# Leaving the count table uncleared but for one column, with two more checks on the destinations

## Chip, core and metric

The kernel runs on one core of a Trainium2 chip. The metric is the device time in microseconds of the slowest core (here the only one), as a median over runs.

## What is computed

Two graph layers on 3125 nodes with 32 features and 103125 edges. The edges are sorted by destination, and every node has a loop edge to itself.

```python
h = relu(layernorm(x))
# layer 0: messages from h[src], edge_attr_4 and the MLP of edge_attr_8, summed over dst
x = x + self_part(h) + segment_sum(messages(h[src], edge_attr_4, mlp(edge_attr_8)), dst) / 4
h = relu(layernorm(x))
# layer 1: the mean of h[src] over the edges of each destination
msg_sum = segment_sum(h[src], dst)
deg = segment_sum(ones, dst)
x = x + msg_sum / maximum(deg, 1)
```

## The kernel before

**Tiling.** Edges are padded to 808 tiles of 128, in 101 groups of 8 tiles (`GROUPS`, `TG`). For each group, POOL gathers the source rows of `h` from an HBM table with eight indirect DMAs, one per tile (L367), into one of four slots of `h_src`. PE runs the edge MLP and makes the weights (L444, L451); DVE multiplies and forms the terms (L849, L856, L869, L871, L878); PE sums the terms by destination (L474).

**The count table.** Layer 1 needs no second gather: `counts` is a table in SBUF of 128 partitions (lane of the source node), 25 rows (block of the source node) and 3150 columns (destination), and holds how many edges run from a node to a destination. It is 16-bit. At the end, PE multiplies it with the new `h` (L553, 625 matmuls). It is filled during layer 0. For each pair of tiles, PE makes a window of 12 columns (`WT`) that begins at the first destination of the pair. ACT copies the upper 11 columns into the table (`write_counts`, L647) and overwrites what stands there. DVE adds the lowest column (`add_shared`, L887), since the pair before may have written it already.

**The clearing.** Before use, all 25 rows are set to zero, in pieces: rows 0 to 10 by a memset on POOL (L360), rows 11 and 12 by a copy on ACT (L578), rows 13 to 18 by a copy on DVE (L796). Rows 19 to 24 lie under the tensors of the preamble (`early`) and are cleared by two DVE copies, L984 at the head of the loop branch and L928 in the middle of the first group. ACT writes no counts before all five have been reported on the semaphore `rows_cleared`. The zeros come from the tile `zero` (L739).

**The preamble.** SP loads `x` first, then the small weights, then the lists of sources, of destinations and of first destinations (404 KB each), in one queue. DVE runs the layer norm as a chain of dependent steps (L714 to L733, each handed on over `preamble_step`). When it is done, SP stores `h` into the HBM table (L314), and POOL starts its gathers when that store has landed (`h_stored`). POOL's queue has its three iotas and its memset ahead of the gathers. After the layer norm, DVE prepares `lane_table`, `key_table` and `place_table`, and computes six checks on the edge list (L768 to L794). PE adds them up over partitions, and DVE turns the sum into a flag, `dense_sb` (L798). Each engine loads the flag and branches: into the loop with the count table, or into a general path that sums row by row.

**Order and limits between engines.** There is no scheduler. Each engine runs its program as it is written. POOL may gather group g when DVE and ACT have read group g-4 (`hv_sh1_ready`, `scaled_ready`) and SP has loaded the indices of g, which SP does once the terms of group g-4 are finished (`terms_ready`). DVE's product with the edge directions (L826) and ACT's scaling (L635, L638) wait for all eight gathers of their group.

Of the kernel before, what the change touches and what calls it, by code (L numbers as in the profile page):

```python
# [16 lines left out]
F32 = mybir.dt.float32  # L17
# [3 lines left out]
ALU = mybir.AluOpType  # L21
ACT = mybir.ActivationFunctionType
X = mybir.AxisListType.X

P = 128
# [24 lines left out]
POOL_ROWS, ACT_ROWS = 11, 2  # L50
EARLY = 19
EARLY_WORDS = (BLOCKS - EARLY) * ACOLS // 2
INPUTS = 5 * TILES + 4 * NF
# [7 lines left out]
def build(nc, x, src, dst, first, pair_first, sh, rad, w1, w2, w3, bias12, b3, wself, ident, spread, out):  # L61
# [3 lines left out]
    with ctx:  # L65
# [25 lines left out]
        zero = sb("zero", [P, 1], F32)  # L91
        checks = sb("checks", [P, 8], F32)
# [44 lines left out]
        def cleared(first_row, end):  # L137
            return counts[:, first_row:end, :].rearrange("p a b -> p (a b)").bitcast(F32)

# [26 lines left out]
        zero_ready = sem("zero_ready")  # L166
# [55 lines left out]
        rows_cleared = sem("rows_cleared")  # L222
# [131 lines left out]
        def _(pool):  # L354
# [5 lines left out]
            nc.gpsimd.memset(cleared(0, POOL_ROWS), 0.0).then_inc(rows_cleared, 1)  # L360
# [17 lines left out]
            with pool.If(general(pool)):  # L378
                pool.wait_ge(rows_cleared, 3)
                nc.gpsimd.iota(iota_all, pattern=[[1, ACOLS]], base=0, channel_multiplier=0,  # L380
                               allow_small_or_imprecise_dtypes=True).then_inc(iota_all_ready, 1)
                pool.wait_ge(h_stored, 32)
                pool.wait_ge(tile_summed, TILES)

                def regather(g, slot, use, first_step, last):
                    if not first_step:
                        pool.wait_ge(tile_summed, TILES + TG * g - 3 * TG)
                    nc.gpsimd.tensor_copy(idx_sb[:, slot, :], src_all[:, bass.ds(g * TG, TG)]).then_inc(idx_copied, 1)
                    pool.wait_ge(idx_copied, g + 1)
                    pool.sem_inc(gathers_start, 1)  # L390
                    for t in range(TG):
                        nc.gpsimd.indirect_dma_start(
                            rows[:, slot, t, 0:F], None, h_table,
                            bass.IndirectOffsetOnAxis(ap=idx_sb[:, slot, t:t + 1], axis=0)).then_inc(sources_again_landed[slot], 16)
                fetch_groups(pool, regather)

        @block.tensor
        def _(pe):
# [24 lines left out]
            for c in range(BANKS):  # L423
                pe.wait_ge(h_t_copied, c + 1)
                n = min(4, BLOCKS - 4 * c)
                nc.tensor.matmul(ps[0:F, c, 0:n * P], wself_sb[:, :], agg_t[:, c * 512:c * 512 + n * P], start=True, stop=False)
                for k in range(n):
                    m = nc.tensor.matmul(ps[0:F, c, k * P:(k + 1) * P], x_turned[:, 4 * c + k, :], ident_sb,
                                         start=False, stop=(k == n - 1))
                m.then_inc(self_ready, 1)  # L430
                if c == 4:
                    pe.wait_ge(checks_ready, 1)
                    nc.tensor.matmul(ps[0:1, 7, 0:1], checks[:, 6:7], checks[:, 7:8], start=True, stop=True
                                     ).then_inc(verdict_ready, 1)
# [106 lines left out]
            with pe.If(dense(pe)):  # L541
# [3 lines left out]
                for part, (k0, k1) in enumerate(HALVES):  # L545
# [3 lines left out]
                    for b in (*range(BLOCKS - 2), BLOCKS - 1, BLOCKS - 2):  # L549
                        cols = min(P, ACOLS - b * P)  # L550
# [20 lines left out]
        def _(act):  # L571
# [4 lines left out]
            def clear(first_row, end):  # L576
                n = (end - first_row) * ACOLS // 2
                return nc.scalar.copy(cleared(first_row, end), zero[:, :].to_broadcast((P, n)))  # L578

# [14 lines left out]
            act.wait_ge(zero_ready, 1)  # L594
            clear(POOL_ROWS, POOL_ROWS + ACT_ROWS).then_inc(rows_cleared, 1)
# [56 lines left out]
            def step(g, slot, use, first_step, last):  # L652
# [3 lines left out]
                if first_step:  # L656
                    act.wait_ge(rows_cleared, 5)
# [39 lines left out]
        def _(dve):  # L697
# [41 lines left out]
            nc.vector.memset(zero[:, :], 0.0).then_inc(zero_ready, 1)  # L739
            dve.wait_ge(zero_ready, 1)  # L740
# [40 lines left out]
            nc.vector.tensor_reduce(checks[:, 3:4], place_table[:, :, :], X, ALU.min)  # L781
# [8 lines left out]
            for k, (op, bound) in enumerate(((ALU.is_le, WT - 1), (ALU.is_ge, 0), (ALU.is_le, WG - 1), (ALU.is_ge, 0),  # L790
                                             (ALU.is_ge, 1), (ALU.is_le, 0))):
                nc.vector.tensor_scalar(checks[:, k:k + 1], checks[:, k:k + 1], float(bound), None, op)
            link(nc.vector.memset(checks[:, 7:8], 1.0))
            nc.vector.tensor_reduce(checks[:, 6:7], checks[:, 0:6], X, ALU.min).then_inc(checks_ready, 1)  # L794
            n = (EARLY - POOL_ROWS - ACT_ROWS) * ACOLS // 2
            nc.vector.tensor_copy(cleared(POOL_ROWS + ACT_ROWS, EARLY), zero[:, :].to_broadcast((P, n))).then_inc(rows_cleared, 1)  # L796
# [110 lines left out]
            def step(g, slot, use, first_step, last):  # L907
# [72 lines left out]
            with dve.If(dense(dve)):  # L980
# [3 lines left out]
                nc.vector.tensor_copy(early[:, 0:INPUTS], zero[:, :].to_broadcast((P, INPUTS))).then_inc(rows_cleared, 1)  # L984
# [14 lines left out]
            with dve.Else():  # L999
                dve.wait_ge(rows_cleared, 3)  # L1000
# [108 lines left out]
```

## Time and profile before

| | us |
|---|---|
| median of 3 runs | 1132.53 |
| lowest and highest run | 1130.98, 1135.35 |
| the profiled execution, its own time | 1129.24 |
| the span of that execution's profile | 1127.4 |
| first gather starts, last gather starts | 27.55, 1070.7 |
| POOL busy, DVE busy in the span | 813.5, 983.2 |

The profile is one execution. Its time is 3.3 us below the median of the runs, and 1.8 us lie outside its span. A row of the timeline gives the start, the duration, the engine and line, and in brackets how long the engine had been idle and what ended that. PEclk is the granted TensorE clock, where 1.00 is 2.4 GHz and 0.50 is 1.2 GHz.

### The profile page before, as it was taken

Reading aid. Unit: us, or ns where it says so; the run is one execution under the profiler, and the core shown is the slowest. Engines: PE = TensorE matmul, PEld = TensorE weight load, DVE = VectorE, ACT = ScalarE, POOL = GpSimd, SP = SyncE. Lnnn points to the kernel's source line nnn. Section 1 sums busy time; section 2 is a strip of 40 time slices with the busy share of each in tenths; the row PEclk is TensorE's granted clock in tenths of the full one; section 3 lists DMA queues with packets and bytes.
Section 4 is the critical chain, followed back from the end, with each engine's and each line's share of the span. In section 5 each row is a group of like instructions: output and inputs, shape, how many; then the busy total and the mean of one; then the engine's idle time right before and its main releaser. Section 6 shows DMA issues by size and latency. Waiting matters only on the chain.

```text
span 1127.4 us, 26824 instructions
## 1 busy us (share of the span) xinstructions
PE 903.3 (80%) x5791; PEld 429.9 (38%) x5791; DVE 983.2 (87%) x2538; ACT 738.4 (65%) x3059; POOL 813.5 (72%) x816
## 2 busy tenths in 40 slices
PE   2788888888888888888888888877787888878858
PEld 1333333334333433333333333333333333333338
DVE  7989898998889899888889898989889998989854
ACT  4266776676667676676667676777677667766730
POOL 5877777777777777777777777777777777777700
PEclk9879999999999999999999999999999999999978
DMA  4011111111111111111111111111111111111101
GB/s 90 9 18 20 18 19 17 19 18 19 17 18 19 19 17 19 19 19 18 17 19 19 18 17 19 19 19 17 18 19 19 17 19 19 18 17 19 15 4 19
DMA packets 69196, 21.78 MB, mean 19 GB/s; under 512 B 53838, under 2 KB 67168, under 8 KB 69168
## 3 DMA queue, kind: packets, MB, share of 16 engines
q0 software_dynamic: 25856, 13.29, 8.0%
q1 hardware_dynamic: 43312, 8.15, 4.0%
q8 instruction: 13, 0.21, 0.1%
q14 instruction: 15, 0.12, 0.0%
HBM read 20.56 MB, written 0.81 MB: 19 GB/s over the span
## 4 chain that ended last, share of the span: by engine, by line
POOL 55%; issue 28%; DMA 7%; DVE 5%; PE 4%; POOLq 1%; SPq 1%; DVEq 1%; ACT 0%; ACTq 0%
POOL h_src L367 55%; DMA h_src<-h_table,idx_sb 4%; DMA idx_sb<-src 2%; PE ps L553 2%; DVE stat L715 1%; DVE lhs L835 1%; DVE t L869 1%; SPq L292 1%; PE ps L474 1%; DVE hot L814 1%; DMA h_table<-counts 0%; DMA counts<-x 0%; PE ps L464 0%; PE ps L451 0%; POOLq L365 0%
## 5 line engine op out<-in xcount | busy, mean ns | idle before, releaser
L367 POOL DMA_INDIRECT h_src<-h_table,idx_sb x808 | 798.1, 988 | 257.5 <-issue 241.4
L474 PE MATMUL ps<-work,hot 128*40 128x280 f32 x1616 | 234.9, 410 | 89.7 <-DVE packed L902 89.0
L451 PE MATMUL ps<-w_sb,y 64*128 64x256 f32 x1616 | 220.1, 394 | 0.0
L621 ACT ACTIVATE hot<-iota_w,cur 128x40 f32<-128x40 f32 x808 | 200.0, 328 | 0.0
L849 DVE TENSOR_TENSOR work<-ps,lhs 128x768 f32<-128x768 f32 x202 | 192.5, 953 | 3.1 <-PE ps L451 2.9
L856 DVE TENSOR_TENSOR work<-ps,lhs 128x768 f32<-128x768 f32 x202 | 191.3, 947 | 0.0
L638 ACT ACTIVATE lhs<-h_src,sh_sb 128x32 f32<-128x32 f32 x808 | 181.9, 308 | 0.0
L590 ACT ACTIVATE y<-ps,b_sb 128x256 f32<-128x256 f32 x202 | 84.7, 470 | 146.8 <-PE ps L407 146.8
L451 PEld LDWEIGHTS ps<-w_sb,y 64*128 64x128 f32 x1616 | 163.0, 199 | 18.1
L474 PEld LDWEIGHTS ps<-work,hot 128*40 128x40 f32 x1616 | 91.6, 117 | 205.2 <-issue 162.4
L647 ACT CAST counts<-ps 128x275 f32 x404 | 161.0, 399 | 11.7 <-DVE counts L928 7.2
L814 DVE TENSOR_TENSOR hot<-iota_k,key_table 128x1200 f16<-128x1200 f16 x202 | 158.3, 784 | 0.0
L464 PE MATMUL ps<-hot 128*128 128x300 f16 x808 | 145.1, 303 | 6.0 <-ACT shared L650 2.9
L407 PE MATMUL ps<-y,w_sb 128*128 128x512 f32 x202 | 115.0, 652 | 13.0 <-ACT y L585 13.0
L403 PE MATMUL ps<-packed 16*128 16x512 f32 x202 | 116.8, 658 | 6.6 <-DMA packed<-rad 6.6
L464 PEld LDWEIGHTS ps<-hot 128*128 128x128 f16 x808 | 63.7, 99 | 111.0 <-ACT shared L650 71.7
L887 DVE TENSOR_TENSOR counts<-counts,shared 128x25 f16 x404 | 104.5, 259 | 0.6 <-ACT shared L650 0.4
L585 ACT ACTIVATE y<-ps,b_sb 128x512 f32<-128x512 f32 x101 | 69.4, 687 | 52.5 <-PE ps L403 52.4
L635 ACT COPY lhs<-h_src 128x64 f32<-128x64 f32 x101 | 24.6, 244 | 116.8 <-DMA h_src<-h_table,idx_sb 111.4
L482 PE MATMUL ps<-ident_w,agg_sb 128*32 128x40 f32 x202 | 23.7, 199 | 91.1 <-DVE agg_sb L894 91.1
L806 DVE CAST cur<-place_table 128x8 f32 (+1 forms) x101 | 22.9, 226 | 79.7 <-issue 75.9
L814 DVE TENSOR_TENSOR hot<-iota_a,lane_table 128x512 f16<-128x512 f16 x202 | 85.2, 422 | 0.5 <-issue 0.4
(111 smaller groups left out, 861.4 us busy)
## 6 DMA issues: line engine op xcount, KB each, us to landing
h_src<-h_table,idx_sb POOLq DMA_INDIRECT x808
packed<-rad SPq DMA_DIRECT2D x101, 32.0 KB, 1.7
idx_sb<-src SPq DMA_DIRECT2D x101, 4.0 KB
sh_sb<-sh SPq DMA_DIRECT2D x101, 16.0 KB
counts<-src SPq DMA_DIRECT2D x1, 404.0 KB, 3.2
counts<-dst SPq DMA_DIRECT2D x1, 404.0 KB, 3.8
counts<-first SPq DMA_DIRECT2D x1, 404.0 KB, 5.2
h_table<-counts SPq DMA_DIRECT2D x1, 400.0 KB, 4.3
```

The source lines that it names most:

```text
L367: nc.gpsimd.indirect_dma_start(h_src[:, slot, t, :], None, h_table, bass.IndirectOffsetOnAxis(ap=idx_sb[:, slot, t:t + 1], axis=0)).then_i ...
L403: nc.tensor.matmul(mlp_ps, w1_sb, rad_sb[:, slot, :], start=True, stop=True).then_inc(layer1_ready, 1)
L407: nc.tensor.matmul(mlp_ps, w2_sb[:, :], y2[:, slot % 2, :], start=True, stop=True).then_inc(layer2_ready, 1)
L451: m = nc.tensor.matmul(tpw_ps[:, half, t * NTP:(t + 1) * NTP], y2[q, slot % 2, edges:edges + P], w3_sb[q, :], start=False, stop=(k == 1))
L464: m = nc.tensor.matmul(cnt_ps[:, pair % 2, :], oh_a[:, half, t % TH, :], oh_k[:, half, t % TH, :], start=(t % 2 == 0), stop=(t % 2 == 1))
L474: m = nc.tensor.matmul(agg_ps[t % 2 * UPPER:t % 2 * UPPER + WG, :], oh_w[:, t, :], terms[:, t, :], start=(t < 2), stop=(t >= TG - 2))
L621: m = nc.scalar.activation(oh_w[:, t, :], iota_w[:, :], ACT.Abs, scale=-1.0, bias=cur[:, slot % 4, t:t + 1])
L638: m = nc.scalar.activation(lhs[:, slot % 2, t, 0, :], h_src[:, slot, t, :], ACT.Copy, scale=sh_sb[:, slot, t, 0:1])
L647: nc.scalar.copy(counts[:, :, bass.ds(base + 1, WT - 1)], window[:, :, 1:WT]).then_inc(counts_written, 1)
L814: nc.vector.tensor_tensor(to[:, half, :, :].rearrange("p t (m d) -> p t m d", d=2), iota[:, :].rearrange("p (m d) -> p m d", d=2).unsqueez ...
L849: nc.vector.tensor_tensor(prod_s.rearrange("p t (k w u) -> p t k w u", k=3, w=MUL), w[:, :, 0:192].rearrange("p t (k w u) -> p t k w u", k ...
L856: nc.vector.tensor_tensor(vec_terms[:, ts, :, 0:64], w[:, :, 192:256].unsqueeze(2).to_broadcast((P, TH, 3, 64)), lhs_v[:, slot % 2, ts, :] ...
```

## The change

All clearing of whole rows goes: POOL's memset, ACT's copy, DVE's three copies, the tile `zero` and their semaphores. In the first group, DVE now clears column 0 of all rows (25 elements per partition) where the third copy stood, and ACT waits for that (`column_cleared`).

The table is then complete only if every other column is written before it is added to or read. Two new checks test that: the first destinations of neighbouring pairs lie at most 11 apart (`WT - 1`), and the very first destination is 0. A check that the places are not negative is dropped. The result matmuls read 53 columns in the last block and no longer 78, so that none of the unwritten columns past 3125 is read.

```diff
-            nc.gpsimd.memset(cleared(0, POOL_ROWS), 0.0).then_inc(rows_cleared, 1)
             pool.wait_ge(h_stored, 16)
...
-                        cols = min(P, ACOLS - b * P)
+                        cols = min(P, N - b * P)
...
-            act.wait_ge(zero_ready, 1)
-            clear(POOL_ROWS, POOL_ROWS + ACT_ROWS).then_inc(rows_cleared, 1)
             act.wait_ge(x_landed, 32)
...
                 if first_step:
-                    act.wait_ge(rows_cleared, 5)
+                    act.wait_ge(column_cleared, 1)
...
-            nc.vector.memset(zero[:, :], 0.0).then_inc(zero_ready, 1)
-            dve.wait_ge(zero_ready, 1)
...
-            nc.vector.tensor_reduce(checks[:, 3:4], place_table[:, :, :], X, ALU.min)
+            nc.vector.tensor_copy(checks[:, 6:7], first_bc[:, 0:1])
...
+            pair_firsts = paired(first_bc)[:, :, 0:1].rearrange("p a b -> p (a b)")
+            link(nc.vector.tensor_tensor(scratch_f[:, 0:later], pair_firsts[:, 1:], pair_firsts[:, 0:later], ALU.subtract))
+            link(nc.vector.tensor_reduce(checks[:, 3:4], scratch_f[:, 0:later], X, ALU.max))
...
-            n = (EARLY - POOL_ROWS - ACT_ROWS) * ACOLS // 2
-            nc.vector.tensor_copy(cleared(POOL_ROWS + ACT_ROWS, EARLY), zero[:, :].to_broadcast((P, n))).then_inc(rows_cleared, 1)
             dve.wait_ge(verdict_ready, 1)
...
                     dve.wait_ge(self_ready, BANKS)
-                    nc.vector.tensor_copy(early[:, INPUTS:], zero[:, :].to_broadcast((P, EARLY_WORDS - INPUTS))
-                                          ).then_inc(rows_cleared, 1)
-                    dve.wait_ge(rows_cleared, 5)
+                    nc.vector.memset(counts[:, :, 0:1], 0.0).then_inc(column_cleared, 1)
+                    dve.wait_ge(column_cleared, 1)
...
                 dve.wait_ge(h_turned, BANKS)
-                nc.vector.tensor_copy(early[:, 0:INPUTS], zero[:, :].to_broadcast((P, INPUTS))).then_inc(rows_cleared, 1)
                 nc.vector.memset(agg_ps, 0.0).then_inc(aggregate_added, 1)
```

The lines of the changed kernel are numbered 9 to 20 lower. On POOL, between the constants' memsets and the gathers, before:

```order
L356 IOTA iota_a 128x128
L356 IOTA iota_k 128x300
L358 IOTA iota_w 128x40
L360 MEMSET counts 128x17325
L367 DMA h_src<-h_table,idx_sb 128x32 x32
```

and in the changed kernel:

```order
L348 IOTA iota_a 128x128
L348 IOTA iota_k 128x300
L350 IOTA iota_w 128x40
L358 DMA h_src<-h_table,idx_sb 128x32 x32
L268 UNCONDITIONAL_BRANCH
```

The memset of 17325 words per partition is gone, and the first 32 gathers stand right behind the iotas.

On DVE, from the checks on the places up to the flag `dense_sb`, before:

```order
L780 TENSOR_REDUCE checks<-place_table 128x1
L781 TENSOR_REDUCE checks<-place_table 128x1
L782 TENSOR_TENSOR counts<-counts 128x793
L784 TENSOR_REDUCE checks<-counts 128x1
L786 TENSOR_TENSOR counts<-counts 128x806
L788 TENSOR_REDUCE checks<-counts 128x1
L792 TENSOR_SCALAR checks<-checks 128x1 x6
L793 MEMSET checks 128x1
L794 TENSOR_REDUCE checks<-checks 128x1
L796 COPY counts<-zero 128x9450
L798 TENSOR_SCALAR dense_sb<-ps 1x1
```

and in the changed kernel:

```order
L762 TENSOR_REDUCE checks<-place_table 128x1
L763 CAST checks<-counts 128x1
L764 TENSOR_TENSOR counts<-counts 128x793
L766 TENSOR_REDUCE checks<-counts 128x1
L768 TENSOR_TENSOR counts<-counts 128x806
L770 TENSOR_REDUCE checks<-counts 128x1
L773 TENSOR_TENSOR counts<-counts 128x403
L774 TENSOR_REDUCE checks<-counts 128x1
L777 TENSOR_SCALAR checks<-checks 128x1 x7
L778 MEMSET checks 128x1
L779 TENSOR_REDUCE checks<-checks 128x1
L781 TENSOR_SCALAR dense_sb<-ps 1x1
```

One reduce over `place_table` became a copy of one element. A subtraction and a reduce over 403 elements were added, the single-element comparisons are seven, and the copy of 9450 words is gone.

On DVE, from the branch to the first group, before:

```order
L265 TENSOR_LOAD dense_sb
L980 COMPARE_AND_BRANCH
L984 COPY counts<-zero 128x7240
L985 MEMSET ps 128x280
L806 CAST cur<-place_table 128x8
L814 TENSOR_TENSOR hot<-iota_a,lane_table 128x512
L814 TENSOR_TENSOR hot<-iota_k,key_table 128x1200
L826 TENSOR_TENSOR hv_sh<-h_src,sh_sb 128x192
```

and in the changed kernel:

```order
L257 TENSOR_LOAD dense_sb
L962 COMPARE_AND_BRANCH
L966 MEMSET ps 128x280
L789 CAST cur<-place_table 128x8
L797 TENSOR_TENSOR hot<-iota_a,lane_table 128x512
L797 TENSOR_TENSOR hot<-iota_k,key_table 128x1200
L809 TENSOR_TENSOR hv_sh<-h_src,sh_sb 128x192
```

The copy of 7240 words ahead of the first group is gone; the rest keeps its order.

## Rows read from the trace of the kernel before

**Rows 1.** Page, part 1: busy us, share of the span and instructions of each engine
```profile
PE 903.3 (80%) x5791; PEld 429.9 (38%) x5791; DVE 983.2 (87%) x2538; ACT 738.4 (65%) x3059; POOL 813.5 (72%) x816
```

**Rows 2.** Line L367: duration ns min/median/max, idle before it, who waited for it
```profile
L367 POOL DMA_INDIRECT h_src<-h_table,idx_sb x808: 940/944/5709, 27.5 to 1070.7; - x162
...
  issue: 241.4, 792
...
  ACT lhs L635: 111.4, 84
```

**Rows 3.** Timeline, 0 to 25 us: start us, us, engine line op out<-in
```profile
1.48 14.53 POOL L360 MEMSET counts<- 128x17325 f32 x1
...
6.52 9.52 DVE L715 TENSOR_SCALAR stat<-stat 128x25 f32<-128x25 f32 x1
...
19.15 0.18 DVE L719 TENSOR_SCALAR stat<-stat 128x25 f32<-128x25 f32 x1
...
20.92 1.39 DVE L733 SCALAR_TENSOR_TENSOR counts<-counts,stat 128x200 f32<-128x200 f32 x4
...
22.33 0.38 SPq L314 DMA_DIRECT2D h_table<-counts  x1
```

**Rows 4.** Timeline, 33 to 58 us, same columns: checks, clears, start of the loop
```profile
33.75 0.98 DVE L781 TENSOR_REDUCE checks<-place_table 128x1 f32<-128x808 f16 x1
...
36.67 1.00 DVE L786 TENSOR_TENSOR counts<-counts 128x806 f32<-128x806 int32 x1
...
39.31 5.08 DVE L796 COPY counts<-zero 128x9450 f32<-128x9450 f32 x1
...
44.30 0.14 DVE L798 TENSOR_SCALAR dense_sb<-ps 1x1 int32<-1x1 f32 x1
...
45.27 0.61 PE L444 MATMUL ps<-b_rows,ones_bf 64*128 64x512 bf16 x2 [3.01 <-DVE dense_sb L798]
...
45.79 3.93 DVE L984 COPY counts<-zero 128x7240 f32<-128x7240 f32 x1 [1.35 <-issue]
...
56.05 1.31 DVE L928 COPY counts<-zero 128x2210 f32<-128x2210 f32 x1
```

**Rows 5.** Timeline of POOL alone, 20 to 60 us, same columns
```profile
27.55 1.10 POOL L367 DMA_INDIRECT h_src<-h_table,idx_sb  x1 [11.54 <-DMA h_table<-counts]
...
36.74 1.75 POOL L367 DMA_INDIRECT h_src<-h_table,idx_sb  x1 [0.31 <-issue]
38.79 5.71 POOL L367 DMA_INDIRECT h_src<-h_table,idx_sb  x1 [0.30 <-issue]
...
46.06 4.48 POOL L367 DMA_INDIRECT h_src<-h_table,idx_sb  x1 [0.30 <-issue]
...
55.96 1.51 POOL L367 DMA_INDIRECT h_src<-h_table,idx_sb  x1 [0.30 <-issue]
```

**Rows 6.** Windows of line L367: stretch, its us, POOL busy (count), PEclk, DMA share, GB/s
```profile
79.90:1070.60 990.70, 754.50 (x775) 0.98 0.12 18
612.20:692.70 80.50, 61.06 (x64) 1.00 0.12 18
774.70:815.90 41.20, 31.52 (x32) 1.00 0.11 18
```

**Rows 7.** Windows: us, PE, PEld, DVE, ACT, POOL busy (count), PEclk, DMA share, GB/s
```profile
14.00:15.00 1.00, 0.00 (x0) 0.00 (x0) 1.00 (x1) 0.00 (x0) 1.00 (x1) 1.00 0.50 150
15.00:16.00 1.00, 0.00 (x0) 0.00 (x0) 1.00 (x1) 0.00 (x0) 1.00 (x1) 1.00 0.04 8
23.00:24.00 1.00, 0.72 (x1) 0.00 (x0) 0.90 (x5) 0.25 (x1) 0.00 (x0) 1.00 0.61 99
```

**Rows 8.** Timeline of DVE, terms of groups 0 and 1 finished
```profile
62.85 0.26 DVE L878 TENSOR_TENSOR work<-t,sh_sb 128x96 f32<-128x96 f32 x1
...
75.39 0.24 DVE L878 TENSOR_TENSOR work<-t,sh_sb 128x96 f32<-128x96 f32 x1
```

**Rows 9.** Windows, the columns of rows 7
```profile
64.00:68.00 4.00, 4.00 (x12) 1.59 (x12) 3.92 (x10) 2.07 (x10) 3.08 (x4) 0.50 0.16 26
```

More of the change, by code:

```diff
@@ L49 @@
 LOW = 2048.0
-POOL_ROWS, ACT_ROWS = 11, 2
 EARLY = 19
-EARLY_WORDS = (BLOCKS - EARLY) * ACOLS // 2
-INPUTS = 5 * TILES + 4 * NF
 EPS = 1e-5
@@ L90, in build @@
         stat = sb("stat", [P, 4, BLOCKS], F32)
-        zero = sb("zero", [P, 1], F32)
-        checks = sb("checks", [P, 8], F32)
+        checks = sb("checks", [P, 10], F32)
         dense_sb = sb("dense_sb", [1, 1], I32)
@@ L135, in own @@
             return early[:, lead[0] - n:lead[0]]
-        def cleared(first_row, end):
-            return counts[:, first_row:end, :].rearrange("p a b -> p (a b)").bitcast(F32)
         def nodes(flat):
@@ L165, in build @@
         x_landed = sem("x_landed")
-        zero_ready = sem("zero_ready")
         x_turned_ready = sem("x_turned_ready")
@@ L221, in build @@
         dense_ready = sem("dense_ready")
-        rows_cleared = sem("rows_cleared")
+        column_cleared = sem("column_cleared")
         layer0_done = sem("layer0_done")
@@ L432, in _ @@
                     pe.wait_ge(checks_ready, 1)
-                    nc.tensor.matmul(ps[0:1, 7, 0:1], checks[:, 6:7], checks[:, 7:8], start=True, stop=True
+                    nc.tensor.matmul(ps[0:1, 7, 0:1], checks[:, 7:8], checks[:, 8:9], start=True, stop=True
                                      ).then_inc(verdict_ready, 1)
@@ L574, in root @@
                 nc.scalar.activation(stat[:, 1, :], stat[:, 3, :], ACT.Sqrt).then_inc(root_ready, 1)
-            def clear(first_row, end):
-                n = (end - first_row) * ACOLS // 2
-                return nc.scalar.copy(cleared(first_row, end), zero[:, :].to_broadcast((P, n)))
             def silu1(g, slot, first_step):
@@ L789, in _ @@
                                          X, ALU.max))
-            for k, (op, bound) in enumerate(((ALU.is_le, WT - 1), (ALU.is_ge, 0), (ALU.is_le, WG - 1), (ALU.is_ge, 0),
-                                             (ALU.is_ge, 1), (ALU.is_le, 0))):
+            pair_firsts = paired(first_bc)[:, :, 0:1].rearrange("p a b -> p (a b)")
+            link(nc.vector.tensor_tensor(scratch_f[:, 0:later], pair_firsts[:, 1:], pair_firsts[:, 0:later], ALU.subtract))
+            link(nc.vector.tensor_reduce(checks[:, 3:4], scratch_f[:, 0:later], X, ALU.max))
+            for k, (op, bound) in enumerate(((ALU.is_le, WT - 1), (ALU.is_ge, 0), (ALU.is_le, WG - 1), (ALU.is_le, WT - 1),
+                                             (ALU.is_ge, 1), (ALU.is_le, 0), (ALU.is_le, 0))):
                 nc.vector.tensor_scalar(checks[:, k:k + 1], checks[:, k:k + 1], float(bound), None, op)
-            link(nc.vector.memset(checks[:, 7:8], 1.0))
-            nc.vector.tensor_reduce(checks[:, 6:7], checks[:, 0:6], X, ALU.min).then_inc(checks_ready, 1)
-            n = (EARLY - POOL_ROWS - ACT_ROWS) * ACOLS // 2
-            nc.vector.tensor_copy(cleared(POOL_ROWS + ACT_ROWS, EARLY), zero[:, :].to_broadcast((P, n))).then_inc(rows_cleared, 1)
+            link(nc.vector.memset(checks[:, 8:9], 1.0))
+            nc.vector.tensor_reduce(checks[:, 7:8], checks[:, 0:7], X, ALU.min).then_inc(checks_ready, 1)
             dve.wait_ge(verdict_ready, 1)
@@ L999, in _ @@
             with dve.Else():
-                dve.wait_ge(rows_cleared, 3)
                 vector_times_direction(0, 0, 1, True)
```

1 line of the change is left out of this document (removed).

## Prediction, made before the changed kernel had run

> **What bounds the kernel now.** The first view is the page's busy time. DVE is busy for 87% of the span and POOL for 72% [rows 1], which points at DVE. The second view, that of the gathers' line, says otherwise. A gather takes 944 ns in the median, and after nearly every one (792 of 808) POOL is idle for about 0.30 us that only its own issue accounts for [rows 2]. So a gather occupies POOL for 0.944 + 0.305 = 1.25 us, and 8 x 1.25 = 10.0 us is the least that a group can take. The windows on that line show what it does take: 775 gathers in 990.7 us, which is 1.278 us each or 10.23 us a group [rows 6]. POOL never pauses longer in the loop. ACT, which reads the gathered rows, waited for them in 84 of 101 groups [rows 2]. POOL's queue of gathers therefore sets the time from its first gather at 27.55 us [rows 5] to its last at about 1070.7 us. The end then follows in some 56 us that the change hardly touches.
>
> Two things matter for an edit in the preamble: when the first gather can start, and which gathers take longer than 944 ns.
>
> The timeline of the preamble answers both. POOL's memset runs from 1.48 to 16.01 us. The DVE step L715, on 25 elements per partition, starts at 6.52 and ends at 16.04, while its twin L719 takes 0.18 us [rows 3]. It ends 0.03 us after the memset. The layer norm, the store of h and the first gather all stand behind it. The same happens the other way round. The gather that starts at 38.79 takes 5.71 us and ends at 44.50, and DVE's copy L796 ends at 44.39. The gather at 46.06 takes 4.48 us and ends at 50.54, and the copy L984 ends at 49.72 [rows 4, 5]. DVE's plain copies and POOL's work shut each other out.
>
> The Trainium skill (SBUF — State Buffer, section "Who interferes with whom") has this as a rule: VectorE and GpSimd share one pair of SBUF ports, held for a whole instruction, and copies, casts and tensor_scalar on VectorE can take it. The trace agrees at these three places.
>
> **The change, part by part.** The sum is made for the chain of POOL.
>
> 1. POOL's memset goes. L715 should take 0.18 us instead of 9.52, so everything behind it, up to the store of h, comes 9.3 us earlier. Nothing else is late there: ACT, for the root, and SP's queue both stand idle by the earlier time already. This is the largest term: **-9.3**.
>
> 2. The store of h meets other transfers. It is issued at 22.33 now, and its data begin to flow between 23 and 24 us (99 GB/s in that microsecond) [rows 3, 7]. Moved by 9.3 us, that is about 14. The three edge lists still move 150 GB/s from 14 to 15 and are finished in the next microsecond [rows 7]. If both flow side by side the cost is 0. If the whole store waits until 15.3 and all the same startup is paid again, it is 2.3. I take the wait of one queue for the tail of the lists, **+0.9**.
>
> 3. DVE's three copies go. The gathers beside them took 5.71, 4.48 and 1.51 us [rows 5] instead of 0.94: 4.77 + 3.54 + 0.57 = 8.9, **-8.9**. Of the 3.5, the 0.8 us between the copy's end and the gather's end belong to the first casts and compares of the loop, which stay and will meet some gather. I give half back, **+0.4** (bounds 0 and 0.8).
>
> 4. The checks. DVE loses one reduce over 808 elements, 0.90 us from start to start [rows 4]. It gains a subtraction and a reduce over 403 elements, each half of a row like L786 (1.00 us) [rows 4], and two operations on single elements (under 0.1 us each). The net is about +0.3 us on DVE, off POOL's chain. The subtraction reads two SBUF tensors, though, and gathers that overlap such steps are stretched: the one at 36.74 took 1.75 us, 0.8 more than the median, and overlaps L786 [rows 4, 5]. Half of the length is half of that effect at most, and nothing if no gather is then at work. I take **+0.3** (bounds 0 and 0.8).
>
> The Trainium skill, on the same page and in the same section, infers that a tensor_tensor leaves GpSimd's descriptor generation alone, since it takes only the read side of the pair. By that, item 4 would cost nothing on POOL and the sum would be 0.3 larger; the row at 36.74 speaks against it.
>
> 5. ACT's copy of rows 11 and 12 ended before x had landed, and ACT waits for nothing less. Cost and gain 0. The memset of one column on DVE (25 elements) is under 0.1 us. The 53 columns instead of 78 touch 25 of the 625 last matmuls, in weights and not in the length that streams; 0, and at best a few tenths.
>
> Sum: -9.3 + 0.9 - 8.9 + 0.4 + 0.3 = **-16.6 us**.
>
> **Does POOL stay the last one?** DVE has to start its loop at least as much earlier. Its flag step L798 waits behind the copy L796, which ends at 44.39, though the checks are finished at 39.31 [rows 4]. In the changed kernel they end at 39.3 - 9.3 + 0.3 = 30.3, the flag stands near 30.8, and after the 1.35 us of branching [rows 4] the loop starts near 32.2. Now it starts at 49.7 (end of L984), so DVE gains 17.5 us. PE gains less: its first loop matmul is at 45.27, of which 3.0 us were the wait for the flag [rows 4], and the work ahead of it moves only by 9.3. It starts near 34.1, 11.2 us earlier. DVE's first products then wait for PE, and group 0 moves by some 14 us instead of 17. That is inside the slack. POOL's gathers of group 4 start at about 63 in the new time, 16.6 before 80 [rows 6]. They need the terms of group 0, now done at 63.1 [rows 8] and then near 49, plus a few microseconds for the load of the indices. About 10 us stay in hand.
>
> **Against the measured times.** The profiled execution took 1129.24 us with a span of 1127.4. The sum makes that a span of 1110.8 and a time of 1112.6. The median of the runs is 3.3 us above the profiled one, so the median forecast is 1132.5 - 16.6 = **1115.9 us**. A measurement of this kernel can tell about 0.5%, or 5.7 us, from no change.
>
> **The rivals.**
>
> *Another pitch of the gathers.* The loop's pitch depends on how many gathers meet a DVE step that holds them up. Eight groups in a row ran at 10.06 us and four at 10.30 [rows 6]. A changed start can lock DVE and POOL in either phase. Over 97 groups that is (10.30 - 10.23) x 97 = +7 or (10.06 - 10.23) x 97 = -16, so 1123 or 1100. For it: both occur in one execution. Against it: that they alternate, which averages out. 7% for the slow one, 4% for the fast one.
>
> *PE's start decides.* If the loop were paced by PE from its first matmul, only its 11.2 us would be gained: 1121.3. Against it: PE is idle for more than 10% of a group in the loop (8.9 us busy of 10.2, from 903.3 over 101 groups) and ACT waits for POOL. 5%.
>
> *L715 waited for something else.* Then the 9.3 stay and only the copies' 8.2 to 8.9 are gained, 1124. The coincidence within 0.03 us speaks against it. 3%.
>
> *Slower than before: TensorE stays at 1.2 GHz.* After the wait for the flag, PE ran at a granted 0.50 [rows 9], and one group then took 12.5 us (terms of group 0 to those of group 1) [rows 8], 2.3 more than POOL's pace. If the earlier start of PE meets more small waits and the clock stays low, POOL is free of it for about 10 / 2.3 = 4 groups. After that each group costs 2.3, and the gain of 16.6 is gone after 7 more. From about 11 groups in a row on, the kernel is slower, and with 13 it takes 1115.9 + 9 x 2.3 = 1137. Against it: from 80 us on the granted clock is 0.98 in the mean [rows 6]. 3%.
>
> *The change doesn't do what it says.* The stricter checks could turn the flag to 0, and the general path, which sweeps 3150 columns for each of 808 tiles twice, would take well over a millisecond more. From the seeded inputs, the first destinations of neighbouring pairs lie at most 9 apart (limit 11) and the first one is 0. So under 1%.
>
> **How the numbers follow.** The forecast has 77%, with its own range of 1111 to 1121: the bounds of items 2 to 4 give -0.9 to +2.3, and the pitch and the spread of runs (1131.0 to 1135.4) some 3 more either way. The range of 8 in 10 must leave the fast pitch and the slower case out and take in most of the rest: 1108 to 1123. Faster by over 0.5% means below 1126.9. It holds for the forecast, the pitches, PE's start and the lone copies, less a share where two of these meet: 92%. Within 0.5%: 5%. Slower: 3%.
>
> **What would show it.** In the profile after: L715's successor at about 0.2 us, the first gather at 18 to 19 us, no gather of 4 us or more, DVE's loop from 32 to 33 us, the last gather near 1054 and some 56 us behind it. Wrong would be: a first gather after 21 (the store or something new holds it), DVE never waiting for gathers (POOL isn't the bound), or a mean pitch outside 10.15 to 10.3 us, which would move the time by more than all the small terms together.

## The result

The changed kernel took 1113.54 us in the median of four runs (1111.94 to 1115.56), the kernel before 1131.76 beside it. The ratio is 0.984, with a 95% interval of 0.980 to 0.988. Two later series gave 0.9842 (0.9823 to 0.9860) and 0.9853 (0.9833 to 0.9872). The forecast was 1115.9 us; the change won 18.2 us where 16.6 were forecast. In the two later series, with seven and eight runs of the kernel before beside them, it won 17.2 and 17.3; the first series had four, spread over 8 us. The profiled execution took 1111.94 us with a span of 1110.1 (forecast 1112.6 and 1110.8).

The page's busy row of the changed kernel, beside [rows 1]:

```profile
PE 900.5 (81%) x5791; PEld 426.2 (38%) x5791; DVE 963.8 (87%) x2538; ACT 734.8 (66%) x3058; POOL 792.0 (71%) x815
```

The view of the gathers' line, now L358, beside [rows 2]. The longest gather is 1.77 us and no longer 5.71, and ACT still waits for the gathers in 73 groups:

```profile
L358 POOL DMA_INDIRECT h_src<-h_table,idx_sb x808: 940/944/1772, 18.7 to 1054.8; - x162
...
  issue: 241.7, 793
...
  ACT lhs L619: 92.2, 73
```

The timeline of the changed kernel, all engines (start us, us, engine line op), beside [rows 3, 4]:

```profile
6.49 0.18 DVE L699 TENSOR_SCALAR stat<-stat 128x25 f32<-128x25 f32 x1
...
11.54 1.38 DVE L717 SCALAR_TENSOR_TENSOR counts<-counts,stat 128x200 f32<-128x200 f32 x4
...
28.56 0.58 DVE L773 TENSOR_TENSOR counts<-counts 128x403 f32<-128x403 int32 x1
...
30.34 0.16 DVE L779 TENSOR_REDUCE checks<-checks 128x1 f32<-128x7 f32 x1
...
30.78 0.15 DVE L781 TENSOR_SCALAR dense_sb<-ps 1x1 int32<-1x1 f32 x1 [0.28 <-PE ps L423]
...
32.37 0.29 DVE L966 MEMSET ps<- 128x280 f32 x1 [1.45 <-issue]
...
34.39 0.39 PE L434 MATMUL ps<-b_rows,ones_bf 64*128 64x512 bf16 x2 [1.02 <-ACT packed L596]
...
38.74 0.08 DVE L911 MEMSET counts<- 128x25 f16 x1
```

L699 is the old L715. It takes 0.18 us and no longer 9.52. The last steps of the layer norm (L717) start at 11.54 instead of 20.92. The checks end at 30.50 (L779), the flag L781 follows at 30.78 (it stood at 44.30), DVE's loop starts at 32.37 (L966), and PE's at 34.39 (L434, it was 45.27).

The timeline of POOL alone, beside [rows 5]:

```profile
18.67 1.09 POOL L358 DMA_INDIRECT h_src<-h_table,idx_sb  x1 [17.14 <-DMA h_table<-counts]
...
26.57 1.74 POOL L358 DMA_INDIRECT h_src<-h_table,idx_sb  x1 [0.30 <-issue]
28.62 1.33 POOL L358 DMA_INDIRECT h_src<-h_table,idx_sb  x1 [0.30 <-issue]
30.26 0.94 POOL L358 DMA_INDIRECT h_src<-h_table,idx_sb  x1 [0.30 <-issue]
...
32.76 1.06 POOL L358 DMA_INDIRECT h_src<-h_table,idx_sb  x1 [0.30 <-issue]
...
35.37 1.47 POOL L358 DMA_INDIRECT h_src<-h_table,idx_sb  x1 [0.30 <-issue]
```

The first gather starts at 18.67 us, 8.9 earlier. The windows on the gathers' line, beside [rows 6], hold the same 775 gathers, from group 4 on:

```profile
62.30:1054.70 992.40, 756.24 (x775) 0.98 0.12 18
```

Those 775 take 992.4 us and took 990.7 before. The ledger of the profiled executions, on POOL's chain (starts of gathers read from the timeline of POOL):

| | before | after | difference | forecast |
|---|---|---|---|---|
| start of the first gather | 27.55 | 18.67 | -8.9 | -8.4 |
| from there to the first gather of group 4 | 52.43 | 43.67 | -8.8 | -8.2 |
| from there to the last gather (1070.66, 1054.78) | 990.68 | 992.44 | +1.8 | 0 |
| from there to the end of the span | 56.74 | 55.32 | -1.4 | 0 |
| span | 1127.4 | 1110.1 | -17.3 | -16.6 |

Up to group 4 the change won 17.6 us (17.7 and 17.3 in the two later profiles of the changed kernel), 1.0 more than forecast. The last two parts, +1.8 and -1.4, were forecast as 0 and nearly cancel. That the total comes so close is in part luck.

### The profile page after: what moved, and what is told of

It is laid out like the page before. It is cut to its first block, busy times and chain, and to the rows that moved or that the text cites. A ratio compares the mean times of both kernels' runs of the same rounds, so it can differ in the third digit from the quotient of the medians.

```text
span 1110.1 us, 26822 instructions
## 1 busy us (share of the span) xinstructions
PE 900.5 (81%) x5791; PEld 426.2 (38%) x5791; DVE 963.8 (87%) x2538; ACT 734.8 (66%) x3058; POOL 792.0 (71%) x815
## 4 chain that ended last, share of the span: by engine, by line
POOL 45%; issue 27%; DVE 10%; DMA 8%; PE 6%; DVEq 2%; SPq 1%; POOLq 1%; ACT 1%; ACTq 0%
POOL h_src L358 45%; DMA h_src<-h_table,idx_sb 4%; DMA idx_sb<-src 3%; PE ps L543 2%; DVE hot L797 1%; PE ps L464 1%; DVE t L852 1%; DVE work L832 1%; DVE counts L870 1%; DVE lhs L818 1%; DVE work L839 1%; DVEq L250 1%; SPq L284 1%; PE ps L441 1%; PE ps L393 1%
## 5 line engine op out<-in xcount | busy, mean ns | idle before, releaser
L358 POOL DMA_INDIRECT h_src<-h_table,idx_sb x808 | 791.1, 979 | 263.1 <-issue 241.7
L464 PE MATMUL ps<-work,hot 128*40 128x280 f32 x1616 | 238.0, 415 | 85.9 <-DVE packed L885 85.2
L441 PE MATMUL ps<-w_sb,y 64*128 64x256 f32 x1616 | 215.6, 388 | 0.0
L832 DVE TENSOR_TENSOR work<-ps,lhs 128x768 f32<-128x768 f32 x202 | 192.4, 953 | 4.1 <-PE ps L441 3.9
L839 DVE TENSOR_TENSOR work<-ps,lhs 128x768 f32<-128x768 f32 x202 | 191.2, 947 | 0.0
L441 PEld LDWEIGHTS ps<-w_sb,y 64*128 64x128 f32 x1616 | 159.8, 195 | 16.9
L797 DVE TENSOR_TENSOR hot<-iota_k,key_table 128x1200 f16<-128x1200 f16 x202 | 158.3, 783 | 0.0
L454 PEld LDWEIGHTS ps<-hot 128*128 128x128 f16 x808 | 63.2, 99 | 109.1 <-ACT shared L634 64.0
L870 DVE TENSOR_TENSOR counts<-counts,shared 128x25 f16 x404 | 104.2, 258 | 0.6 <-ACT shared L634 0.4
L619 ACT COPY lhs<-h_src 128x64 f32<-128x64 f32 x101 | 24.6, 244 | 104.4 <-DMA h_src<-h_table,idx_sb 92.2
L797 DVE TENSOR_TENSOR hot<-iota_a,lane_table 128x512 f16<-128x512 f16 x202 | 85.5, 423 | 0.5 <-issue 0.4
```

Of the source, the lines that this page charges most:

```text
L358: nc.gpsimd.indirect_dma_start(h_src[:, slot, t, :], None, h_table, bass.IndirectOffsetOnAxis(ap=idx_sb[:, slot, t:t + 1], axis=0)).then_i ...
L441: m = nc.tensor.matmul(tpw_ps[:, half, t * NTP:(t + 1) * NTP], y2[q, slot % 2, edges:edges + P], w3_sb[q, :], start=False, stop=(k == 1))
L454: m = nc.tensor.matmul(cnt_ps[:, pair % 2, :], oh_a[:, half, t % TH, :], oh_k[:, half, t % TH, :], start=(t % 2 == 0), stop=(t % 2 == 1))
L464: m = nc.tensor.matmul(agg_ps[t % 2 * UPPER:t % 2 * UPPER + WG, :], oh_w[:, t, :], terms[:, t, :], start=(t < 2), stop=(t >= TG - 2))
L797: nc.vector.tensor_tensor(to[:, half, :, :].rearrange("p t (m d) -> p t m d", d=2), iota[:, :].rearrange("p (m d) -> p m d", d=2).unsqueez ...
L832: nc.vector.tensor_tensor(prod_s.rearrange("p t (k w u) -> p t k w u", k=3, w=MUL), w[:, :, 0:192].rearrange("p t (k w u) -> p t k w u", k ...
```

## The experiments

All are edits of the changed kernel. The unedited kernel's median was 1112.47 us beside the runs with the whole memset, the copies and the reduces of the same length, and 1113.00 (range 1111.22 to 1114.89) beside the last two. The other four had no unedited kernel beside them; for them ratios to the kernel before are compared, and its own are 0.9842, 0.9842 and 0.9853.

> The changed kernel without an edit, as the common base of the runs beside it. Expected: 1113.5 us in the median, 18 us below the kernel before; first gather at 18.7 us, last at about 1055 us. Every theory expects the same.

Measured: 1112.47 us (1110.85 to 1113.89). The first gather starts at 19.27 us, the last at 1054.4.

**POOL's memset alone.**

```diff
+            nc.gpsimd.memset(cleared(0, 11), 0.0).then_inc(rows_cleared, 1)
             pool.wait_ge(h_stored, 16)
...
+                    dve.wait_ge(rows_cleared, 1)
                     nc.vector.memset(counts[:, :, 0:1], 0.0).then_inc(column_cleared, 1)
```

> POOL's memset of rows 0 to 10 is put back into the changed kernel, all else stays. Theory (the memset shuts out the DVE step behind the first reduce of the layer norm): that step takes 9.5 us instead of 0.18, the first gather moves from 18.7 to 27.5 us, and the time rises by 8.9 us. Rival (that step waited for something else in the kernel before): it stays at 0.2 us and the time stays within 1 us.

Measured: 1121.85 us, 9.4 more than the 1112.47 of the unedited kernel. The timeline of that kernel (L706 is the old L715), and its first gather:

```profile
1.48 14.53 POOL L356 MEMSET counts<- 128x17325 f32 x1
...
6.52 9.53 DVE L706 TENSOR_SCALAR stat<-stat 128x25 f32<-128x25 f32 x1
...
27.53 1.10 POOL L363 DMA_INDIRECT h_src<-h_table,idx_sb  x1 [11.53 <-DMA h_table<-counts]
```

The small step again ends when the memset does, 16.05 against 16.01 us. The first gather of group 4 is at 72.1 us against 62.3, and the last at 1064.7 against 1054.4, so the time goes before the loop. It goes in two parts: the first gather is 8.3 us later (27.53 against 19.27), and from there to group 4 POOL needs 1.6 us more (44.6 against 43.0), since DVE's checks and first steps stretch its gathers by 4.6 us instead of 3.1. The 9.4 us are thus not the 9.3 of the small step alone. The store of h takes 1.0 us less to land here (4.3 us against 5.3), and the stretched gathers more than make up for that.

The same memset, cut to three rows:

```diff
+            nc.gpsimd.memset(cleared(0, 3), 0.0).then_inc(rows_cleared, 1)
```

> POOL's memset is put back into the changed kernel for rows 0 to 2 only (4725 words, 3/11 of 14.5 us = about 4 us, from 1.5 to 5.5 us). Theory (only a memset that is still running when the small DVE step comes at 6.5 us holds it up): the step takes 0.18 us, first gather at 18.7 to 19.3 us, time within 1 us of the changed kernel. Rival (any memset on POOL in the preamble costs in proportion): 3/11 of 9.4, so 2.6 us more.

Measured: 1113.23 us, a ratio of 0.9842 (0.9811 to 0.9874), the unedited kernel's own. The timeline:

```profile
1.47 4.03 POOL L356 MEMSET counts<- 128x4725 f32 x1
...
6.48 0.18 DVE L706 TENSOR_SCALAR stat<-stat 128x25 f32<-128x25 f32 x1
```

The memset ends at 5.50 us, before the small step comes, and nothing is lost. The long memset is still running at 6.5 us and costs all of its rest.

**DVE's three copies alone.**

```diff
+            nc.vector.tensor_copy(cleared(13, EARLY), zero[:, :].to_broadcast((P, (EARLY - 13) * ACOLS // 2))).then_inc(rows_cleared, 1)
             dve.wait_ge(verdict_ready, 1)
...
+                    nc.vector.tensor_copy(early[:, INPUTS:], zero[:, :].to_broadcast((P, EARLY_WORDS - INPUTS))).then_inc(rows_cleared, 1)
...
+                nc.vector.tensor_copy(early[:, 0:INPUTS], zero[:, :].to_broadcast((P, INPUTS))).then_inc(rows_cleared, 1)
```

> DVE's three clearing copies are put back into the changed kernel at their old places, POOL and ACT clear nothing. Theory (they stop the gathers that lie beside them): first gather stays at 18.7 us; gathers of about 5.7, 4.5 and 1.5 us appear; the start of group 4's gathers moves from 62.3 to about 70.5, and the time rises by 8.2 to 8.8 us. Rival (DVE's own later start is what costs): about the same time, so this run alone doesn't separate them; the run with reduces does.

Measured: 1122.27 us (1119.58 to 1124.78), 9.8 more, where 8.2 to 8.8 were expected. The profiled execution has its first gather at 19.2 us and group 4's first at 70.8, 8.6 later than without the copies. The timeline, copies and gathers:

```profile
30.67 5.35 POOL L365 DMA_INDIRECT h_src<-h_table,idx_sb  x1 [0.30 <-issue]
...
30.83 5.08 DVE L791 COPY counts<-zero 128x9450 f32<-128x9450 f32 x1
...
36.33 0.94 POOL L365 DMA_INDIRECT h_src<-h_table,idx_sb  x1 [0.30 <-issue]
...
36.87 4.15 DVE L980 COPY counts<-zero 128x7240 f32<-128x7240 f32 x1 [0.92 <-DVE dense_sb L793]
...
37.58 4.26 POOL L365 DMA_INDIRECT h_src<-h_table,idx_sb  x1 [0.30 <-issue]
```

The gather of 30.67 begins before the copy and ends at 36.02, 0.11 us after it. The gather of 37.58 begins inside a copy that ends at 41.02, and ends at 41.84, 0.82 us after it. The gather of 36.33 was 0.54 us old when that copy began, and it was not held.

Put back one at a time, memset and copies cost 9.4 + 9.8 = 19.2 us, 2 more than the change won in that series. The 1.6 us of stretched gathers in the run with the memset are most of this; the four runs with the copies spread over 5 us, and the rest is not explained.

**The same time on DVE without copies.** Ten reduces stand at the three places, with results that nothing uses:

```diff
+            nc.vector.tensor_reduce(checks[:, 9:10], place_table[:, :, :], X, ALU.max).then_inc(rows_cleared, 1)
+            dve.wait_ge(rows_cleared, 1)
...
```

> Ten reduces over place_table (0.9 us each, five, four and one of them) stand on DVE where the three copies stood, so DVE's loop starts as late as with the copies, about 9 us later than in the changed kernel. Their results are not used. Theory (POOL's chain bounds, and a reduce leaves POOL alone): no gather is stretched by them, group 4's gathers start at 62 to 63 us, and the time rises by 0 to 1 us. Rival (DVE's start sets the time): it rises by 9 us, as with the copies.

Measured: 1114.98 us (1112.54 to 1117.82), 2.5 more than the unedited kernel where 0 to 1 were expected, with overlapping intervals of the ratios (0.9840 to 0.9876 and 0.9823 to 0.9860). The timeline, with the cast that opens the loop and group 4's first gather:

```profile
30.98 0.98 DVE L781 TENSOR_REDUCE checks<-place_table 128x1 f32<-128x808 f16 x1
...
32.06 0.94 POOL L359 DMA_INDIRECT h_src<-h_table,idx_sb  x1 [0.30 <-issue]
...
33.31 0.94 POOL L359 DMA_INDIRECT h_src<-h_table,idx_sb  x1 [0.30 <-issue]
...
41.60 0.16 DVE L800 CAST cur<-place_table 128x8 f32<-128x8 f16 x1
...
63.23 0.94 POOL L359 DMA_INDIRECT h_src<-h_table,idx_sb  x1 [0.30 <-issue]
```

DVE's loop starts at 41.6 instead of 32.6 us, as late as the copies would make it. The gathers beside the reduces take their 0.94 us, and group 4 starts at 63.2, 0.9 later. Of DVE's 9 us of delay some 8 are gone by then. That settles the point which the run with the copies leaves open: DVE's later start was not what cost. The rest of the 2.5 us is not explained beyond the pitch. The profiled execution, the slowest of the four, ran at 10.29 us a group against 10.24.

**The store of h behind or ahead of the edge lists.**

```diff
-            sp.dma_start(src_all, src).then_inc(edges_landed, 16)
-            sp.dma_start(dst_all, dst).then_inc(edges_landed, 16)
-            sp.dma_start(first_bc, first.partition_broadcast(P)).then_inc(edges_landed, 16)
...
             sp.dma_start(h_table.rearrange("(b p) f -> p b f", p=P), h_in).then_inc(h_stored, 16)
+            sp.dma_start(src_all, src).then_inc(edges_landed, 16)
+            sp.dma_start(dst_all, dst).then_inc(edges_landed, 16)
+            sp.dma_start(first_bc, first.partition_broadcast(P)).then_inc(edges_landed, 16)
```

> In the changed kernel SP issues the three edge lists (404 KB each) behind the store of h instead of ahead of it. Theory (the store shares the transfer engines with the tail of the lists, 0.5 us, as read from 4.8 us to landing in the changed kernel and 4.3 before): the store lands in 4.3 us, or later if the lists now compete with it from behind; the first gather starts up to 0.6 us earlier; the lists land about 4 us later, DVE's checks and loop start 3 to 4 us later, and since POOL bounds, the time stays within 1 us of the changed kernel. Rival (DVE's start counts): 3 to 4 us more.

Measured: 1114.68 us, a ratio of 0.9857 (0.9824 to 0.9891), not to be told from the changed kernel's. The store landed after 4.4 us. The timeline:

```profile
12.98 0.38 SPq L303 DMA_DIRECT2D h_table<-counts  x1
...
18.28 1.09 POOL L358 DMA_INDIRECT h_src<-h_table,idx_sb  x1 [16.75 <-DMA h_table<-counts]
...
21.56 0.72 DVE L743 TENSOR_SCALAR counts<-counts 128x808 int32<-128x808 int32 x1 [6.20 <-DMA counts<-first]
```

The first gather is at 18.28 us, 0.4 to 1.0 earlier than in the unedited executions (18.67, 19.27, 19.14). DVE starts on the lists at 21.56 instead of 15.29, later than I expected, and it costs little. But DVE's checks and first steps now hold the early gathers longer: from the first gather to group 4 they are stretched by 4.7 us, against 3.1 to 3.7, and group 4 starts at 62.9, against 62.3 to 62.7. The gain of the store is given back.

**The old checks.** The two operations over 403 elements, the copy of one element and the seventh comparison are out, the reduce over `place_table` is back:

```diff
-            nc.vector.tensor_copy(checks[:, 6:7], first_bc[:, 0:1])
+            nc.vector.tensor_reduce(checks[:, 3:4], place_table[:, :, :], X, ALU.min)
...
-            link(nc.vector.tensor_tensor(scratch_f[:, 0:later], pair_firsts[:, 1:], pair_firsts[:, 0:later], ALU.subtract))
-            link(nc.vector.tensor_reduce(checks[:, 3:4], scratch_f[:, 0:later], X, ALU.max))
```

> The changed kernel with the six checks of the kernel before: the reduce over place_table is back, the subtraction and reduce over 403 elements, the copy of one element and the seventh comparison are out. Theory (a gather that begins while DVE runs an operation with two inputs in SBUF waits for its end, less about 0.13 us): the gather at about 28.6 us takes 0.94 us instead of 1.33, the checks end 0.3 us earlier or 0.3 later within the noise of the other gathers, and the group 4 gathers start 0.4 us earlier. Nothing that the run times could show.

One execution, 1109.22 us. It is below all twelve executions of the unedited kernel (1110.85 the fastest), but one execution can't price a step of this size. The timeline of POOL:

```profile
27.54 1.74 POOL L358 DMA_INDIRECT h_src<-h_table,idx_sb  x1 [0.30 <-issue]
29.59 0.94 POOL L358 DMA_INDIRECT h_src<-h_table,idx_sb  x1 [0.31 <-issue]
```

In the changed kernel the gather behind the one of 1.74 us takes 1.33 (28.62); here it takes 0.94. The first 32 gathers need 42.4 us against 43.0 to 43.7 in the three unedited profiles. So the new checks cost POOL about 0.4 us at this gather, and 0.6 to 1.3 us with what the changed order makes of the others.

**Seven gathers instead of eight.** From group 4 on, the eighth tile of a group keeps older rows:

```diff
-                gather(slot, use)
+                gather(slot, use, TG if first_step else TG - 1)
```

> From group 4 on only seven of eight gathers are issued per group, the eighth tile keeps the rows of an older group, so part of the messages is wrong; all other work stays. Theory (POOL's gathers bound the loop, with DVE close behind at 9.7 us a group): the pitch falls from 10.24 to about 9.7 us a group, and the time by 97 x 0.54 = 52 us, not by the full eighth (97 x 1.28 = 124 us). Rival (DVE or PE bounds already and POOL only keeps pace): the time stays within 5 us.

Measured: 1066.18 us, a ratio of 0.9425 (0.9395 to 0.9455), about 46 less than the changed kernel. The view of the gathers' line:

```profile
L358 POOL DMA_INDIRECT h_src<-h_table,idx_sb x711: 939/945/1765, 18.7 to 997.6; - x178
...
  DMA idx_sb<-src: 35.2, 29
...
  ACT lhs L619: 3.3, 3
```

And one line of its waits (who waited for whom, us in all, times, longest):

```profile
DVE cur L789 <- ACT hot L612: 60.0, 71, 1.3
```

The pitch fell from 10.24 to 9.66 us a group. ACT almost never waits for gathers any more (3 times; 73 times and 92.2 us before), and POOL waits 35.2 us for indices, whose load waits for the terms of the group four before. POOL did bound the loop, by 0.6 us a group. What bounds it next is close behind but isn't DVE alone: DVE is busy for 92% of the loop (89% in the unedited profile) and itself waits 60 us for ACT (L612), where it waited 3 to 5 us in the unedited profiles. The last gather is at 997.6 us, 57 us earlier than otherwise, a little more than the 52 expected. But 67 us follow it, 12 more than otherwise: the other engines have that much more left to do when POOL has finished. That leaves the 46 us.

**A sum written as a reduce.**

```diff
-                nc.vector.tensor_tensor(terms[:, ts, 0:SCA], prod_s[:, :, 0:64], prod_s[:, :, 64:128], ALU.add
+                nc.vector.tensor_reduce(terms[:, ts, 0:SCA], prod_s[:, :, 0:128].rearrange("p t (k n) -> p t n k", k=2), X, ALU.add
```

> In the changed kernel the sum of the two scalar products (the operation with two inputs in SBUF, 0.41 us, 202 times) is written as a reduce over pairs, which reads one input. Theory (gathers are held up only by DVE operations with two inputs in SBUF, and by copies): no gather's end coincides with that line any more, against 30 cases and 3.2 us of stretch between 100 and 1040 us; DVE works about 0.15 us longer each time, which POOL's pace covers; the time changes by -3 to +1 us. Rival (a reduce stops gathers too): as many cases as before, with the reduce's longer duration, and 1 to 3 us more.

Measured: 1115.64 us, 2.6 more than the 1113.00 of the unedited kernel beside it (ratios 0.9869 and 0.9853, intervals overlapping), outside the -3 to +1 expected. The groups of line L854, unedited and then as a reduce (busy us, mean ns, idle before):

```profile
L854 DVE TENSOR_TENSOR work<-work 128x256 f32<-128x256 f32 x202 | 82.6, 409 | 0.0
```

```profile
L854 DVE TENSOR_REDUCE work<-work 128x256 f32<-128x512 f32 x202 | 137.1, 679 | 0.0
```

The mechanism held. Between 100 and 1040 us, 83 gathers begin well inside the reduce (over 0.045 us after its start and over 0.15 before its end), and every one takes its 0.94 us. In the unedited profile 29 gathers begin so inside the sum, and every one is stretched. The time went the other way. The reduce is 0.27 us longer, and the gathers met the other two-input steps about as often as before (125 times) but were held longer by them: the whole stretch is 28.7 us against 24.3. Why they meet them so is the open question of the phase, below.

**Without the gathers of padding.** The last group gathers six tiles:

```diff
+EMPTY = TILES - -(-E // P)
...
-                gather(slot, use)
+                gather(slot, use, TG - EMPTY if last else TG)
```

> In the changed kernel the last group gathers six tiles and no longer eight, since tiles 806 and 807 hold only padding; the waits for that group's gathers are lowered to match, and the padding edges keep rows of an older group, whose messages go to columns and nodes past the last. Theory (each gather at the end of POOL's chain moves the end): the last gather starts 2 x 1.28 = 2.6 us earlier, and the time falls by 2 to 2.6 us. Rival (the last group's other work hides them): the time stays within 0.5 us.

Measured: 1111.88 us in five runs (1110.41 to 1112.28) against 1113.00 (1111.22 to 1114.89), ratios of 0.9837 (0.9822 to 0.9852) and 0.9853 (0.9833 to 0.9872). It is the fastest of the versions that do all the work and were run in series, but by 1.1 us, less than the series can tell. Its last gather:

```profile
1053.07 0.94 POOL L363 DMA_INDIRECT h_src<-h_table,idx_sb  x1 [0.30 <-issue]
```

That is 1.5 us before the 1054.55 of the unedited profile, where 2.6 were expected; the pitch was 0.01 us a group higher in this execution, which is the other 1.1.

## Why the prediction was right, and where a term was off

**POOL bounds the kernel.** Right, and shown from two sides. Nine microseconds more on DVE cost about 2.5, and one gather in eight less gave 46 us. The margin is small, though, 0.6 us in a group of 10.24.

**Item 1, the memset, -9.3.** Right. L699 takes 0.18 us, the last steps of the layer norm start 9.38 us earlier, and the memset put back alone holds the step to 9.53 us again. That it costs 9.4 us in the median is a closer match than it deserves, as said there: by this sum it should have cost 9.3 less item 2's 0.9.

**Item 2, the store beside the lists, +0.9.** The size is right, the way it comes about is not shown. The windows of the changed kernel, columns as in [rows 7], and the page's row of the store (KB, us to landing):

```profile
14.00:15.00 1.00, 0.34 (x1) 0.00 (x0) 0.90 (x4) 0.62 (x2) 0.00 (x0) 1.00 1.10 252
15.00:16.00 1.00, 0.64 (x4) 0.48 (x5) 0.97 (x3) 0.21 (x1) 0.00 (x0) 1.00 1.25 197
16.00:17.00 1.00, 1.00 (x6) 0.71 (x5) 0.96 (x2) 0.54 (x1) 0.00 (x0) 1.00 0.90 141
```

```profile
h_table<-counts SPq DMA_DIRECT2D x1, 400.0 KB, 4.8
```

List tails and store now flow together (252 GB/s from 14 to 15 us, where 150 flowed before). The store took 4.8 us to land, 5.3 and 5.2 in the later profiles of the same kernel, and 4.3 before, 4.3 with the memset put back and 4.4 with the lists behind it. So the cost is 0.5 to 1.0 us. I had put 0 on side by side and 2.3 on a full wait, and 0.9 on something between. Side by side is what came, and it was not free.

**Item 3, DVE's copies, -8.9, and +0.4 given back.** The first half is right: the copies alone cost 8.6 us up to group 4 and 9.8 in the median. The second half is the one step that failed. I put the 0.8 us between a copy's end and the gather's end down to the first casts and compares of the loop, which would stay. They are the gather's own. The run with the copies doesn't show this by itself, since the same casts and compares follow its copy too (0.82 us). But the 155 gathers of the last section, held by compares, sums and products in the loop, also end 0.94 - 0.13 = 0.81 us after what held them, whatever follows. The loop's steps do meet gathers in the changed kernel (1.06 us at 32.76, 1.47 at 35.37), but no more than before: they cost the gathers of the first four groups 0.9 us, and 0.4 and 1.0 in the two later profiles, against 1.1 in the kernel before. The full 8.9 was to be had, and the sum would have been -17.0.

**Item 4, the checks, +0.3.** Right in size, 0.39 us: the gather at 28.62 lies beside the new subtraction L773 (28.56 to 29.14) and takes 1.33. The nearest row gave this, not the rule. The Trainium skill (SBUF — State Buffer, section "Who interferes with whom") infers that a tensor_tensor doesn't hold up descriptor generation. For these indirect gathers the trace says that it does. All of DVE's steps ahead of the flag together, copies left out, stretched the gathers by 2.4 us before and by 2.5 to 2.7 in the three profiles of the changed kernel.

**Item 5.** Right: L911 takes 0.08 us, ACT waits for it 1.5 us in the first group, and nothing behind it is late. The end after the last gather is 1.4 us shorter than before, 0.4 and 1.9 in the later profiles. It goes roughly along with the clock: over 54 us from about the last gather on, the mean granted clock was 0.83, 0.84 and 0.87 against 0.78 before. A part for the 53 columns can't be told from that.

**The slack behind POOL.** The forecast had DVE's loop at 32.2 (32.37), PE's at 34.1 (34.39), and group 0's terms near 49. They came at 45.78, and group 1's 10.4 us later, instead of 12.5 before [rows 8]:

```profile
45.52 0.26 DVE L861 TENSOR_TENSOR work<-t,sh_sb 128x96 f32<-128x96 f32 x1
...
55.92 0.24 DVE L861 TENSOR_TENSOR work<-t,sh_sb 128x96 f32<-128x96 f32 x1
```

PE was faster than in the kernel before, since its first products ran at a granted 1.00: the pair of L434 takes 0.39 us, where L444 took 0.61 [rows 4]. The clock fell only after that, at about 46 us. The windows of the changed kernel, columns as in [rows 7]:

```profile
48.00:52.00 4.00, 4.00 (x19) 1.76 (x16) 4.00 (x11) 1.80 (x9) 3.04 (x4) 0.50 0.09 14
52.00:56.00 4.00, 3.98 (x24) 1.89 (x26) 3.87 (x12) 2.49 (x11) 2.92 (x3) 0.88 0.09 12
```

This stretch at 0.50 lasts about 7 us in the changed kernel, and in its two later profiles the clock stays at 1.00 from 34 to 72 us. Before, it was 0.50 from 45 to 52 us and again from 60 to 72 [rows 9]. The rival with the low clock did not come about, and there was more room than the 10 us that I counted.

**The rivals.** The pitch stayed in the middle, at 10.24 us a group in the profile, and in the repeats (10.24, 10.24). PE's start didn't decide. L715 waited for nothing but the memset. The flag came out as 1, and the loop with the count table ran.

## What to carry to other kernels

Zeroing a table beside a critical chain is not free because its engine is idle: a small operation that ends together with a long one on another engine shows what the long one costs, where the busy share does not. To tell a blocked engine from mere lost time, replace the suspect by operations of the same length that leave the other engine alone. And what stands between the blocker's end and the blocked one's end may be the blocked one's own work, so it is not to be subtracted from the gain. Last, an edit that is put back alone moves the phase of all the rest too: read from its profile which part of the time each wait makes before its median is called the price.

## What the runs showed of the hardware

A gather is open to DVE at two points. The first is its start. If a step of DVE with two inputs in SBUF, or a copy or cast, has been running for some 0.05 us when the gather starts, the gather is stretched by the step's end minus its own start minus 0.13 us. So it is for the cast L755 in the changed kernel (21.43 to 22.43 us): the gather that starts at 21.48 takes 1.77. Another example from the changed kernel's timeline, a compare and a gather:

```profile
148.55 0.78 DVE L797 TENSOR_TENSOR hot<-iota_k,key_table 128x1200 f16<-128x1200 f16 x1
...
148.76 1.38 POOL L358 DMA_INDIRECT h_src<-h_table,idx_sb  x1 [0.30 <-issue]
```

The compare ends at 149.33. 149.33 - 148.76 - 0.13 = 0.44, and the gather takes 1.38 = 0.94 + 0.44. Over the timeline from 100 to 1040 us of the changed kernel, the gathers are stretched by 24.8 us beyond 0.94. In 155 cases with 24.0 us of it, this sum holds within 0.035 us for one line: the compares L797 (86 cases, 16.4 us), the products L809 (28, 3.6), the sums L854 (30, 3.2) or the products L861 (11, 0.8), all tensor_tensor with both inputs in SBUF. None falls on a reduce or on the products L832 and L839, which read one input from PSUM: 250 gathers begin well inside a product and take 0.94 us each. None falls on a two-input step that began after the gather had.

Who is first decides, and closely. In 69 more cases a two-input step with both inputs in SBUF (L797, L809 or L870) spans the gather's start by the trace and ends over 0.15 us later, and the gather still takes 0.94 us. In 68 of them the step had begun at most 0.045 us before the gather (for the last one the sum gives only 0.04 us); in the 155 it had begun at least 0.045 us before. Here the compare began 0.01 us before the gather:

```profile
108.26 0.82 DVE L797 TENSOR_TENSOR hot<-iota_k,key_table 128x1200 f16<-128x1200 f16 x1
108.27 0.94 POOL L358 DMA_INDIRECT h_src<-h_table,idx_sb  x1 [0.30 <-issue]
```

The second point lies later in the gather. A copy stops a gather that had begun 0.16 us before it as well, up to 0.11 us after the copy's end (35.91 and 36.02 in the run with the copies), which the two-input steps don't do. So did one that began 0.52 us into a gather [rows 4, 5]; one that began 0.54 us into the gather of 36.33 didn't. So the start meets both kinds, and a later part meets copies alone. Which step of the gather's work lies at either point, no trace here shows. The Trainium skill, in the same section, says that a VectorE instruction with two SBUF inputs contends with a GpSimd instruction that reads SBUF. The trace agrees, if a gather counts as one.

The stretch of all gathers together, about 2% of the kernel, makes the pitch wander between 10.05 and 10.43 us in blocks of four groups within one execution. What sets the phase between DVE and POOL stays open; no run was made for it.
